# Two probability chunks transposed by VectorE and brought through DRAM, attended a step later; the fourth head normalised on ScalarE

**Profile.** The page is one execution under the profiler, slowest core; times in us unless marked ns, Lnnn a source line. Parts: engine busy times, 40 slices in busy tenths (PEclk is TensorE's granted clock), DMA queues, the critical chain, the costliest instruction groups (busy, mean ns, idle before and its releaser), DMA issues.

```text
span 1392.0 us, 24621 instructions
## 1 busy us (share of the span) xinstructions
PE 1369.8 (98%) x7744; PEld 1188.9 (85%) x7744; DVE 1005.6 (72%) x2232; ACT 779.5 (56%) x1624; POOL 721.5 (52%) x906
## 2 busy tenths in 40 slices
PE   8999999999999999999999999999999999999998
PEld 6888877788888888888888888888888888888886
DVE  4544422877787877887778877877887778777776
ACT  4644311465665666566666655665666666655564
POOL 0333145376565555556655665565556555655533
PEclk9999999999999999999999999999999999999999
DMA  8666576143244223333443343224322433332324
GB/s 189 215 223 226 198 264 201 35 116 101 70 138 109 71 70 116 101 70 73 121 113 77 77 119 101 70 71 116 101 70 71 118 107 81 78 75 75 98 79 182
DMA packets 213942, 159.54 MB, mean 115 GB/s; under 512 B 143446, under 2 KB 188119, under 8 KB 208599
## 3 DMA queue, kind: packets, MB, share of 16 engines
q1 hardware_dynamic: 209752, 124.82, 33.1%
q0 software_dynamic: 4096, 33.56, 7.0%
HBM read 152.04 MB, written 39.86 MB: 138 GB/s over the span
## 4 chain that ended last, share of the span: by engine, by line
PE 90%; DVE 5%; issue 1%; ACT 1%; POOL 1%; DMA 1%; SPq 0%; DVEq 0%; POOLq 0%; ACTq 0%
PE ps L1221 25%; PE ps L1223 25%; PE ps L1222 25%; PE ps L1479 10%; PE ps L1401 2%; PE ps L1238 1%; DVE w_lo L885 1%; PE ps L1405 1%; DVE wq_lo L885 0%; ACT b_up L647 0%; POOL prob L628 0%; PE ps L1315 0%; PE ps L1314 0%; DVE prob L1149 0%; DMA xT<-in_xT 0%
## 5 line engine op out<-in xcount | busy, mean ns | idle before, releaser
L628 POOL TENSOR_SCALAR prob<-prob,row_inv 128x640 f32<-128x640 f32 x256 | 202.0, 802 | 364.3 <-DVE row_inv L1157 359.5
L838 ACT ACTIVATE prob<-prob,neg_max 128x640 f32<-128x640 f32 x256 | 212.7, 831 | 128.3 <-DVE neg_max L1149 128.3
L647 ACT ACTIVATE pT_hi<-ps 128x512 fp32r<-128x512 f32 x320 | 170.5, 603 | 199.3 <-PE ps L1479 199.1
L1149 DVE CUSTOM_DVE_ANT_0 prob<-ps,row_mask,neg_scale 128x640 f32<-128x640 f32 x256 | 223.9, 883 | 55.4 <-PE ps L1223 50.3
L885 DVE TENSOR_TENSOR pT_lo<-ps,pT_hi 128x512 fp32r<-128x512 f32 x320 | 202.2, 679 | 39.7 <-ACT pT_hi L647 39.7
L1479 PE MATMUL ps<-ident,prob 128*128 128x128 f32 x1280 | 169.1, 275 | 3.2 <-POOL prob L628 3.2
L1479 PEld LDWEIGHTS ps<-ident,prob 128*128 128x128 f32 x1280 | 146.4, 140 | 29.6 <-POOL prob L628 4.8
L1221 PE MATMUL ps<-kT_hi,qT_hi 128*128 128x320 f32 x512 | 159.0, 311 | 1.2 <-POOL kT_lo L600 1.0
L1222 PE MATMUL ps<-kT_lo,qT_hi 128*128 128x320 f32 x512 | 158.7, 310 | 0.0
L1223 PE MATMUL ps<-kT_hi,qT_lo 128*128 128x320 f32 x512 | 158.6, 310 | 0.0
L553 POOL DMA_DIRECT2D kv_rows<-in_kv x128 | 62.6, 489 | 151.7 <-issue 108.0
(11 more groups left out here) (243 smaller groups left out, 3423.5 us busy)
## 6 DMA issues: line engine op xcount, KB each, us to landing
kv_rows<-in_kv POOLq DMA_DIRECT2D x128, 256.0 KB, 4.4
k_in<-kv_rows SPq DMA_DIRECT2D x256, 64.0 KB, 3.7
v_in<-kv_rows SPq DMA_DIRECT2D x64, 256.0 KB, 2.8
wq_in<-in_wq SPq DMA_DIRECT2D x8, 1536.0 KB, 8.1
row_mask<-mask_rows SPq DMA_DIRECT2D x64, 160.0 KB, 4.0
w_in<-in_w SPq DMA_DIRECT2D x9, 1024.0 KB, 5.9
wo_in<-in_wo SPq DMA_DIRECT2D x8, 1024.0 KB, 7.2
xs_even_hi<-xs_rows SPq DMA_DIRECT2D x28, 256.0 KB, 3.8
```

The source lines that it names most:

```text
L628: gp.tensor_scalar(prob[:, h, :], prob[:, h, :], row_inv[:, h:h + 1], 1.0, ALU.mult, ALU.mult).then_inc(s_pn, 1)
L647: return act.activation(out, in_, ACT.Copy)
L838: act.activation(prob[:, h, :], prob[:, h, :], ACT.Exp, bias=neg_max[:, h:h + 1], scale=-1.0, accum_out=row_sum[:, h:h + 1]).then_inc(s_e, 1)
L1149: dve.tensor_tensor_reduce(out=prob[:, h, :].rearrange("p (k n) -> p k n", k=2), in0=ps[:, bank:bank + 2, 0:KHALF], in1=row_mask[u][:].rea ...
```

**Timings so far.**

| what | value |
|---|---|
| median of 3 runs | 1395.25 us (1394.26 to 1395.59) |
| profiled execution, its span | 1393.62 us, 1392.0 us |
| TensorE busy, VectorE, ScalarE, GpSimd | 98%, 72%, 56%, 52% |
| transposes of probabilities (L1479), first and last start | 289.2 and 1354.1 us |
| mask rows issued once a step, three in a row | 692.89, 709.64, 726.56 us |
| DMA engines, mean busy from 692 to 826 us | 0.35, at 93 GB/s |
| 256 KB stores of xs, issue to landing (median) | 2.1 to 2.5 us |
| 256 KB load of values, 64 KB load of keys (medians) | 2.8, 3.7 us |

**Task.**

```python
q = rope(rmsnorm(x @ Wq.T)); k = rope(rmsnorm(x @ Wk.T)); v = x @ Wv.T
k_all = concat([kc, k]); v_all = concat([vc, v])        # 640 keys
scores = einsum('bqhd,bkhd->bhqk', q, k_all) * SCALE    # masked by cache length
probs = softmax(scores)
o = einsum('bhqk,bkhd->bqhd', probs, v_all)
x = x + o.reshape(B, S, HQ * D) @ Wo.T
```

**Patch.** Of the 5 key chunks of a step, chunks 2 and 3 (`LATE_CHUNKS`) are no longer turned by TensorE. VectorE transposes them in 32 x 32 blocks, SyncE stores the result to DRAM and loads it back in four pieces that complete the transpose. In the next step ScalarE and GpSimd split it, and TensorE attends it in the middle of the query projection, so that the sum of attended rows closes there. The last step turns all five as before. The fourth head is normalised by ScalarE, the other three by GpSimd. The orders on ScalarE, VectorE and TensorE change with it: the new key's and value's rows are read out before the cached keys are split, the query squares and the query rope come behind the attended rows, and the queries are turned before the first chunk is attended, the key after the second. The loads of wq and wo are cut into pieces spread over steps, and some tiles are put elsewhere.

```diff
 # SyncE
+            def bounce_late(n):
+                sp.wait_ge(s_lt, n)
+                sp.dma_start(prob_rows.rearrange("q j n -> q (j n)"),
+                             prob_turned[:].rearrange("p j c h b -> p (j c h b)")).then_inc(s_ls, 16)
+                sp.wait_ge(s_ls, 16 * n)
+                sp.wait_ge(s_pv, n)
+                for j in range(D // PAGE):
+                    sp.dma_start(f32(late(pTl))[cut(j, PAGE)].rearrange("a (i n) -> a i n", i=D // PAGE),
+                                 prob_rows[:, j].rearrange("(i a) n -> a i n", a=PAGE)).then_inc(s_ld, 16)
...
                     load_kv(g, b, b % 2, n)
                     load_mask(b, b % 2, n)
                     load_xs(b, b % 2, n)
+                    bounce_late(n - 1)
 # GpSimd
+            def late_lo(n):
+                gp.wait_ge(s_lh, n)
+                gp.tensor_tensor(late(pTl), f32(late(pTl)), f32(late(pTh)), ALU.subtract).then_inc(s_ll, 1)
...
+                if not is_step(n, 1):
+                    late_lo(number(gp, n - 1))
-                for h in range(QH):
+                for h in range(QH - 1):
 # ScalarE, step
-                attended(n)
+                if not is_step(n, 1):
+                    late_hi(number(act, n - 1))
                 for h in range(QH):
                     act.wait_ge(s_s[h], n)
                     act.activation(prob[:, h, :], prob[:, h, :], ACT.Exp, ...)
+                h = QH - 1
+                act.wait_ge(s_ri[h], n)
+                act.activation(prob[:, h, :], prob[:, h, :], ACT.Copy, scale=row_inv[:, h:h + 1]).then_inc(s_pna, 1)
...
-                    keys(n)
                     project(n, 1 - u)
+                    keys(n)
+                    attended(n)
+                    values(n, 1 - u)
...
+                    square_queries(n)
 # VectorE, step
                 masked(3)
                 inverse(1)
-                attended(n)
                 inverse(2)
                 inverse(3)
...
                     rope_k(n, shifted(b, 1), 1 - u)
+                    turn_late(n)
+                    attended(n)
                     rope_q(n, shifted(b, 1))
+            def turn_late(n):
+                dve.wait_ge(s_pn, n * (QH - 1))
+                dve.wait_ge(s_pna, n)
+                for k, c in enumerate(LATE_CHUNKS):
+                    ins = dve.transpose(prob_turned[:, :, k].rearrange("p j h b -> p h j b"),
+                                        prob[:, :, cut(c)].rearrange("p h (j b) -> p h j b", b=PAGE))
+                ins.then_inc(s_lt, 1)
 # TensorE, step
                     next_kv((2, 3))
-                    project_q(next_w, next_xs)
+                    project_q(next_w, (0, 1), next_xs)
+                if not is_step(n, 1):
+                    pe.wait_ge(s_ll, n - 1)
+                    for c in LATE_CHUNKS:
+                        ins = mm3(ps[:, 6, :], both(v[1 - u], c), late_cols(c), False, c == LATE_CHUNKS[-1])
+                    ins.then_inc(s_pv, 1)
+                if not last:
+                    project_q(next_w, (2, 3), next_xs)
...
                 project_out(1 - w if is_row(b, 0) and not is_step(g, 0) else w)
+                if not last:
+                    turn_queries(n)
                 pe.wait_ge(s_vl, n)
                 pe.wait_ge(s_vnl, n)
                 attend(0)
-                turn(KC - 1)
+                if last:
+                    turn(KC - 1)
                 attend(1)
                 if not last:
-                    turn_queries(n)
+                    turn_key(n)
```

More of the change, by code:

```diff
@@ L44 @@
 QKV = QH * D + 2 * D
+LATE = 2
+LATE_CHUNKS = range(KC - 1 - LATE, KC - 1)
+EARLY_CHUNKS = [*range(KC - 1 - LATE), KC - 1]
 LORA_SCALE, MOE_SCALE, LANG_BIAS = 0.5, 2.0, 5.0
@@ L157, in cond_resid_kernel @@
         q_b = at("q_b", 91136, [P, QH, D], F32)
[L158 to L162, removed]
+        q_rot = at("q_rot", 147456, [P, QH, D], F32)
+        k_a = at("k_a", 121856, [P, D], F32)
+        k_b = at("k_b", 122368, [P, D], F32)
+        k_sum = at("k_sum", 3360, [P, D], F32)
+        k_rot = at("k_rot", 68864, [P, D], F32)
+        prob_turned = at("prob_turned", 93184, [P, D // PAGE, LATE, QH, PAGE], F32)
         qTh, qTl = pair("qT", 97280, 99328, [P, QH * S])
@@ L176, in cond_resid_kernel @@
         xs_rows = nc.dram_tensor("xs_rows", (B, P, 2, C, S), F32, kind="Internal").ap()
+        prob_rows = nc.dram_tensor("prob_rows", (P, D // PAGE, LATE * QH * PAGE), F32, kind="Internal").ap()
         kv_rows = nc.dram_tensor("kv_rows", (B, L, G, 2 * D), F32, kind="Internal").ap()
@@ L235, in cond_resid_kernel @@
         s_ptt = sem("pT_ready")
-        s_pth = [sem(f"pT_hi_ready{c}") for c in range(KC)]
+        s_pth = sem("pT_hi_ready")
         s_ptl = sem("pT_lo_ready")
+        s_lt, s_ls, s_ld = sem("late_prob_turned"), sem("late_prob_stored"), sem("late_prob_loaded")
+        s_lh, s_ll = sem("late_pT_hi"), sem("late_pT_lo")
+        s_vnh = sem("v_new_hi")
+        s_pna = sem("last_head_prob_ready")
         s_pv, s_oth, s_otl = sem("attended"), sem("oT_hi_ready"), sem("oT_lo_ready")
@@ L246, in cond_resid_kernel, with late @@
         f32 = lambda a: a.bitcast(F32)
+        def late(t):
+            return t[:, KC - 1 - LATE:KC - 1, :].rearrange("p c n -> p (c n)")
         def halves(t):
@@ L318, in loads_of_xs, with early_chunks, turns_of @@
             return (n // 2 - 3) * 32 if isinstance(n, int) else (n - B) // 2 * 32 + 32
+        def early_chunks(last):
+            return [*EARLY_CHUNKS, *LATE_CHUNKS] if last else EARLY_CHUNKS
+        def turns_of(n, k):
+            per_step = len(EARLY_CHUNKS)
+            return n * per_step - per_step + (k + 1) if not isinstance(n, int) else (n - 1) * per_step + k + 1
         def wq_split_late(g, b):
@@ L396, in _, with load_wq, load_wo @@
             sp.wait_ge(s_res, 2 * C)
[L398 to L402, removed]
+            def load_wq(g, w, which):
+                for c in which:
+                    if c == 2 and g > 0:
+                        sp.wait_ge(s_wqd, g * 64 + 32)
+                    sp.dma_start(wq_in[w][:, c], ap["wq"][g, :, c]).then_inc(s_wqd, 16)
+            def load_wo(g, w, which):
+                for h in which:
+                    if g > 0 and h > 0:
+                        sp.wait_ge(s_wod, g * 64 + h * 16)
+                    sp.dma_start(wo_in[w][:, h], ap["wo"][g, :, h]).then_inc(s_wod, 16)
+            def bounce_late(n):
[7 more added lines that the diff above has]
+                                 prob_rows[:, j].rearrange("(i a) n -> a i n", a=PAGE)).then_inc(s_ld, 16)
             def load_mask(b, u, n=None):
@@ L431, in load_kv @@
                 sp.dma_start(v_in[u][:], rows[:, D:].rearrange("(c p) n -> p c n", p=P)).then_inc(s_vd[u], 16)
-            load_wq(0, 0)
-            load_wo(0, 0)
+            load_wq(0, 0, range(C))
+            load_wo(0, 0, range(QH))
             sp.wait_ge(s_page[0], 2 * NPP * 16)
@@ L448, in group @@
             def group(g, w):
-                last = is_step(g, G - 1)
+                last = g == G - 1
                 if not last:
-                    if is_step(g, 0):
+                    if g == 0:
                         sp.wait_ge(s_xst, 64)
@@ L454, in group @@
                         sp.wait_ge(s_q, g * B)
[L455 to L462, removed]
-                    else:
-                        load_xs(b, u, n)
-                for u in (0, 1):
-                    load_step(2 + u, u)
-                if not last:
[L469 to L475, removed]
+                for b in range(2, B):
+                    n = g * B + b
+                    if not last and b < 4:
+                        load_wq(g + 1, 1 - w, (2 * b - 4, 2 * b - 3))
+                    load_kv(g, b, b % 2, n)
+                    load_mask(b, b % 2, n)
+                    if g == 0:
+                        store_xs(b, xs_of[b % 2])
+                    else:
+                        load_xs(b, b % 2, n)
+                    bounce_late(n - 1)
+                    if not last and b >= 4:
+                        if b == 4:
+                            sp.wait_ge(s_wo, g * B + 1)
+                        load_wo(g + 1, 1 - w, (b - 4,))
+                if not last:
+                    if g == 0:
                         sp.wait_ge(s_xst, 32 * B)
                     for u in (0, 1):
-                        n = number(sp, g * B + B + u)
+                        n = g * B + B + u
                         load_kv(g + 1, u, u, n)
@@ L481, in group @@
                         load_xs(u, u, n)
+                        bounce_late(n - 1)
+                else:
+                    bounce_late(G * B - 1)
             def load_w3(b):
@@ L608, in _ @@
             xs_lo(0, 0, xs0)
+            gp.wait_ge(s_mst, 16)
             rotate(0)
@@ L760, in split_wq @@
                 for c in which:
-                    act.wait_ge(s_wqd, (g + 1) * 16)
```

(87 more changed lines are left out.)

**Predicted.** TensorE, 98% busy, would come to wait for the rotated query and key: 17.4 us a step rather than 15.8, some 0.6 us more than before, +38 us over 63 steps, to 1433 us; 8 times in 10 between 1375 and 1460.

**After the run.** New time over old: 1.0897, so slower.

The kernel takes 1520.31 us (1518.64 to 1521.75) against 1395.38 us in the same comparison: a ratio of 1.0897, 95% interval 1.0878 to 1.0916, or 125 us slower.

The account below looks back on a forecast made before the run.

Parts of the forecast that it names:

- the first mechanism: Each step: VectorE work ahead of the query rope delays rotated query and key 2.1 us, so TensorE waits longer than transposes lasted.
- the saving: TensorE, 63 steps: removing 8 of 20 probability transposes saves 1.05 us a step, 66 us in all, if nothing else binds.
- the step: Attention step, set by the wait for rotated query and key: 17.4 us rather than 15.8, some 0.6 us more than before.
- 0.8 us at least: End of step, behind the rotated key: its turn, its high and low part and the first scores take at least 0.8 us.
- the way through DRAM shouldn't bind: Late chunks' trip: about 2.6 us for the store and 4 us for four loads, claimed not to limit the step.
- ends about when the next step starts: Late chunks' store and reload through DRAM: claimed complete about when the next step starts, hence not binding.
- The strongest way to the other side: VectorE chain shorter or overlapping, rotated key 1 us earlier: step 16.3 us, kernel 1363 us; chance of faster 0.27.

**Why the prediction was wrong.**

The forecast was slower, 1433 us with 1375 to 1460 as its range; measured were 1520.3 us. The direction and the first mechanism were right. One loss was missed altogether and another was mis-sized.

**The main cause.** In a step, VectorE makes the key rope, then the low part of the attended rows, then the query rope; GpSimd makes the rotated query and key from these, TensorE turns them, and only then can the next step's scores start. The change put two block transposes, 1.22 us together, and the attended rows' low part, 0.65 us, into this chain ahead of the query rope, and it made the addition that ends the key rope longer, by 0.45 us in the mean. The chain became longer than TensorE's own work, so that the 8 transposes removed from TensorE brought nothing. With the block transposes and the trip through DRAM both left out the kernel took 1394.1 us, with the trip alone left out 1471.2 us: the 77 us between them are 1.22 us for each of 63 steps, all of it on the path. Of the 125 us, 49 came from the first head group, by the order in which SyncE issues: with only the store and reload of the late chunks issued ahead of the next x pieces there, the kernel took 1471.0 us. The other 76 (1471.0 - 1395.4) arose in all steps, by the longer chain.

**Right: the saving is real but doesn't reach the end.** TensorE was said to save about 66 us and to wait for longer than that. The transposes' busy time fell by 73.5 us (169.1 to 95.6). TensorE's whole busy time doesn't show it: 129.3 of 140 us in the later groups, 16.6 us a step, where it was 16.8. The records of matmuls that follow each other overlap (one with 512 columns lasts 0.39 us and the next starts 0.23 us behind it), and at each wait the tail of one counts in full. By the starts it does show. In the step of 17.96 us the starts lie further apart than that by about 1.3 us in front of the output projection, 0.4 in front of the rotated key, 0.3 in front of the scores and 0.1 elsewhere, which leaves some 15.9 us of work, an estimate; forecast were 15.8.

**Right in kind, short in size: the step.** Forecast were 17.4 us a step, 0.6 more than before, measured 17.94 where it was 16.77, 1.17 more. This alone would have missed the range: without the loss in the first group the kernel took 1471.0 us, above 1460. From the start of the step to the query rope: 11.4 us forecast, 11.73 measured. To the turn of the rotated key: 16.6 forecast, 16.89 measured. From there to the next scores: "0.8 us at least", measured 1.07, in which TensorE also attends the last chunk. Against the step of the kernel before the sum closes: its key was turned at 14.56 us, and 2.19 us later came the scores (16.75); now it is turned 2.33 us later, and the scores come 1.07 us behind that (17.96).

The step of the forecast that failed here lies in front of the query rope: of what VectorE does there, the addition that ends the key rope was left at its old length. It averaged 0.805 us before and 1.251 us after. In the step compared it went from 0.73 to 1.34 us and put off what follows by 0.6 us; that the two transposes and the low part took 1.80 us together, and not 2.08, hid half of it. The addition runs beside GpSimd's subtraction for the cached keys (1.29 us), which the change's order on ScalarE moves and which now starts 0.10 us ahead of it. In the kernel before it started 0.70 us ahead, with less of it left to run:

```profile
712.17 1.28 POOL L600 TENSOR_TENSOR kT_lo<-kT_raw,kT_hi 128x512 fp32r<-128x512 f32 x1
...
712.87 0.73 DVE L1109 TENSOR_TENSOR k_sum<-k_a,k_b 128x128 f32<-128x128 f32 x1
```

When that subtraction waited until the addition was done, the addition took 0.28 us, the step 16.95 us in the mean and the kernel 1459.0 us instead of 1520.3. So 1.0 us of each step was this one collision: the change adds 0.45 us of it by the means, and the rest stood in the kernel before too. The Trainium skill, page SBUF — State Buffer, section Who interferes with whom, says that a VectorE instruction with two SBUF inputs contends with a GpSimd instruction that reads SBUF, that the shared pair of ports is locked and not divided, and that the order of issue decides which of the two waits. The trace agrees: both inputs of the addition are in SBUF, and it ends 0.15 us after the GpSimd instruction (743.77 against 743.62; 713.60 against 713.45 in the kernel before), not at its own length. By that rule this pair was one to price before the change was timed.

**Also seen, not forecast: a second wait on the same chain.** TensorE waits 1.17 us for the low part of the attended rows in front of the output projection. After it, TensorE runs without a gap up to the rotated key and waits 0.17 us there. The projection's operand is thus about as late as the key. Which one alone would hold the step was not separated by a run; both come behind the block transposes and the addition. Nor did the other parts of the change, the loads of wq and wo in pieces and the tiles put elsewhere, have a run of their own.

**Wrong: "the way through DRAM shouldn't bind".** The trip was judged by its length, about 6.6 us, and that held roughly: from the store's issue to the copy behind the reload it was 7.4 us in a step of the first group, and 6.9 us where the transposes stood behind the query rope. In the later groups it was off the path, since the kernel without the trip took the same 1471.2 us as the kernel with it well placed (1471.0). The step that failed was that it "ends about when the next step starts": this counts from the moment at which VectorE has turned the chunks, and leaves out that SyncE has to be free to issue the store. In the first head group SyncE first waits for the next row's x pieces, which are split at the very end of a step. The late chunks left about 9 us late, ScalarE waited 9.8 us with the exponentials behind it, and seven steps took 22 to 28 us. With only the store and reload issued first, these seven took 127.6 us instead of 177.3, and the kernel 1471.0 us: 49.3 us of the 125 were that order. The granted clock of TensorE in that stretch, 0.85 against 1.00 before (1.00 is 2.4 GHz, its other level 1.2 GHz), went back to 0.98 with it, so it was a consequence of the waits; what part of the 49 us it added was not measured by itself. The Trainium skill, page DMA: Bandwidth & Descriptors, section Anatomy of one DMA, splits a transfer into about 2 us fixed and bytes over 436 GB/s, as fitted on the GpSimd path; for the store's 512 KB that gives 3.2 us as an estimate. The trace has 2.6 us for SyncE's, and the measurement decides.

**The strongest way to the other side** was a chain 1 us shorter, a step of 16.3 us and 1363 us. A chain 1.0 us shorter was measured: with the subtraction behind the addition and the first group mended too, the kernel took 1406.5 us, not 1363. Its steps are 17.0 us, not 16.3, because they start from 17.94. To come under the kernel before, a further gain on the chain is needed. Moving the block transposes behind the query rope isn't it: with the first group mended this gave 1518.8 us, where the transposes in their old place gave 1471.0, because the trip then starts 2.5 us later, ScalarE waits for it (4.2 us in one of the steps), and the exponentials of the next step stand behind that wait.

**What to carry to other kernels.**

Work taken off the busiest engine is worth something only as far as the loop that feeds it back has room. Write down, from one step of the timeline, the chain from one step's first instruction to the next one's and its slack, before pricing what is removed; here a busy share of 98% hid a chain with no slack. A new transfer has to be placed in the issuing queue of every stage, prologue and first pass included: ask what the queue waits for right in front of it. And where a change shifts an instruction of GpSimd, look which VectorE instruction with both inputs in SBUF it now runs beside.

**What the runs showed that was not expected.**

- A VectorE addition of 128x128 takes 0.28 us alone and up to 1.34 us beside a GpSimd subtraction that started 0.10 us earlier; one wait on GpSimd, which had time to spare (busy 54% of the span), was worth 61 us.
- One megabyte more through the DMA engines in each step (share 0.34 before, 0.50 after, from 700 to 840 us) had no price that could be measured: 1471.0 us with it, 1471.2 us without.
- The granted clock fell to 0.85 over 150 us in which TensorE was busy 110 us; it was 0.98 in the same stretch at 135.5 us busy.
